# TensorE's second half of a head pair in another order: compressed transposes before prob's of step 2, next pair's logits before prob times V of step 2

## The diff under test

On TensorE, logits of step 2 go ahead of the q projections; the compressed transposes move from before the second convolution quarter to behind prob times V of step 1; the transposes of step 2 and the third quarter then go ahead of the first compressed product; the next pair's first logits move up ahead of prob times V of step 2; the second compressed product and the first two output projections come between the transposes of step 3 and its prob times V; the last convolution quarter goes behind that. Which matmul starts the bank's second half changes with it (`start=`), and `pv` of step 2 takes over the wait for the copy of the first half. ScalarE and DVE are put in an order that goes with it: on DVE, blocks 4 and 5 of `scores` go ahead of the compressed softmax's second part, and DVE copies one of the two turned banks of step 2.

```diff
@@ pv, comp_out (TensorE)
                 def pv(step):
-                    if step == 0:
-                        pe.wait_ge(o_evac, p * 2 + FREE_BANK)
+                    if step % 2 == 0:
+                        pe.wait_ge(o_evac, p * 2 + (step // 2 + FREE_BANK))
...
-                                                 start=(b == 0), stop=True, skip_group_check=True)
+                                                 start=(b == 0 or (b == 4 and c == 0)), stop=True, skip_group_check=True)
...
                 def comp_out(half):
-                    if half == 0:
-                        for b in range(2):
-                            pe.wait_ge(emptied[b], pr.ordinal(f"c{b}", PAIR_ITEMS if prep else LAST_ITEMS))
-                    else:
-                        pe.wait_ge(o_evac, p * 2 + (1 + FREE_BANK))
+                    for b in range(2):
+                        pe.wait_ge(emptied[b], pr.ordinal(f"c{b}", PAIR_ITEMS if prep else LAST_ITEMS))
...
-                              start=(half == 1), stop=(half == 0), skip_group_check=True).then_inc(comp_done, 1)
+                              start=False, stop=True, skip_group_check=True).then_inc(comp_done, 1)
@@ pair (TensorE)
                 turn_probs(0)
+                sims(p, s, 2)
                 if prep:
                     item("q0", project(0, 0))
                     item("q1", project(0, 1))
-                sims(p, s, 2)
-                if prep:
...
                 sims(p, s, 3)
-                comp_turn()
                 if prep:
                     conv(nx, 16, 32)
                 pv(1)
+                comp_turn()
+                turn_probs(2)
+                if prep:
+                    conv(nx, 32, 48)
                 comp_out(0)
-                turn_probs(2)
-                if prep:
-                    conv(nx, 32, 48)
+                if prep:
+                    sims(p + 1, nx, 0)
+                pv(2)
+                turn_probs(3)
                 comp_out(1)
-                pv(2)
                 y(0)
                 y(1)
-                turn_probs(3)
+                pv(3)
                 if prep:
                     conv(nx, 48, CBS).then_inc(conv_done, 1)
-                pv(3)
-                if prep:
-                    sims(p + 1, nx, 0)
                 y(2)
                 y(3)
@@ turned, pair (ScalarE)
-                    for sub in range(2):
+                    for sub in range(1 if step == 2 else 2):
...
+                turned(0)
+                if prep:
                     second_half("v1")
-                turned(0)
-                if prep:
-                    evac("q0")
                 act.wait_ge(cs_ready, p + 1)
                 act.activation(c_e[:], c_s[:], ACT.Exp).then_inc(ce_ready, 1)
                 if prep:
+                    evac("q0")
+                exps(p, 4)
+                if prep:
                     second_half("q1")
+                exps(p, 5)
+                if prep:
                     evac("t0")
-                exps(p, 4)
-                exps(p, 5)
                 turned(1)
-                evac("c0")
                 exps(p, 6)
                 exps(p, 7)
+                evac("c0")
                 turned(2)
+                if prep:
+                    exps(p + 1, 0)
                 turned(3)
                 if prep:
-                    exps(p + 1, 0)
                     exps(p + 1, 1)
@@ pair (DVE)
+                def turned_2():
+                    dve.wait_ge(pt_done, p * T + (6 + FREE_PT))
+                    dve.wait_ge(pv_done, p * T + (4 + FREE_PV))
+                    dve.tensor_copy(turned_o[:, 0, 1], p_pt[1][:]).then_inc(pt_evac, 1)
...
                 row_scale(2, 2)
+                scores(p, 4)
+                scores(p, 5)
                 dve.wait_ge(ce_ready, p + 1)
...
-                scores(p, 4)
                 if prep:
                     evac("t1")
-                scores(p, 5)
-                row_scale(4)
-                row_scale(5)
-                evac("c1")
+                row_scale(4, 2)
                 scores(p, 6)
                 scores(p, 7)
+                evac("c1")
+                turned_2()
+                row_scale(6, 2)
                 o_out(0)
-                row_scale(6, 2)
+                if prep:
+                    scores(p + 1, 0)
+                    scores(p + 1, 1)
                 y_add(0)
                 y_add(1)
+                o_out(1)
                 if prep:
                     conv_out(p + 1, pr.nxt, pr.nxt_use)
-                o_out(1)
-                if prep:
-                    scores(p + 1, 0)
-                    scores(p + 1, 1)
                 y_add(2)
                 y_add(3)
```

More of the change, by code:

```diff
@@ L659, in pair @@
                 pv(1)
-                comp_out(0)
+                comp_turn()
                 turn_probs(2)
@@ L663, in pair @@
                     conv(nx, 32, 48)
+                comp_out(0)
+                if prep:
+                    sims(p + 1, nx, 0)
+                pv(2)
+                turn_probs(3)
                 comp_out(1)
-                pv(2)
                 y(0)
                 y(1)
-                turn_probs(3)
+                pv(3)
                 if prep:
                     conv(nx, 48, CBS).then_inc(conv_done, 1)
-                pv(3)
-                if prep:
-                    sims(p + 1, nx, 0)
                 y(2)
@@ L824, in pair @@
                     evac("v0")
-                    second_half("v1")
                 turned(0)
                 if prep:
-                    evac("q0")
+                    second_half("v1")
                 act.wait_ge(cs_ready, p + 1)
@@ L999, in _ @@
             dve.wait_ge(gates, 2)
-            CCHAIN, LCHAIN = 8, 5
+            CCHAIN, LCHAIN = 8, 4
             def scores(p, b):
@@ L1085, in pair @@
                 dve.tensor_tensor(out=c_p[:, :, 1], in0=c_f[:], in1=c_p[:, :, 0], op=ALU.subtract).then_inc(pc_ready, 1)
-                scores(p, 4)
                 if prep:
                     evac("t1")
-                scores(p, 5)
-                row_scale(4)
-                row_scale(5)
-                evac("c1")
+                row_scale(4, 2)
                 scores(p, 6)
                 scores(p, 7)
+                evac("c1")
+                turned_2()
+                row_scale(6, 2)
                 o_out(0)
-                row_scale(6, 2)
-                y_add(0)
-                y_add(1)
-                if prep:
-                    conv_out(p + 1, pr.nxt, pr.nxt_use)
-                o_out(1)
                 if prep:
@@ L1104, in pair @@
                     scores(p + 1, 1)
+                y_add(0)
+                y_add(1)
+                o_out(1)
+                if prep:
+                    conv_out(p + 1, pr.nxt, pr.nxt_use)
                 y_add(2)
```

## The computation

```python
x = layernorm(inp)
# attention on rms_norm(x), 32 heads of 64, 1024 tokens
q, k, v = split(rms_norm(x) @ w_qkv)
kb = (k + k_pos) in blocks of 64 tokens;  vb = (v + v_pos) likewise
ck = einsum('bhnti,hoit->bhno', kb, kc_w) + kc_b     # compressed keys, one per block
cv = einsum('bhnti,hoit->bhno', vb, vc_w) + vc_b
comp  = softmax(q @ [mem_k, ck].T, masked) @ [mem_v, cv]
local = softmax(q @ k_window.T, masked to 128 back) @ v_window
cw = sigmoid(rms_norm(x) @ w_comb + b_comb)
attn = ((cw0 + cw1) * local + cw2 * comp) @ w_out
out = inp + attn + ffn(x)                            # ffn: ternary weights, exact gelu
```

## Where the time went without the edit

| what | value |
|---|---|
| median of 3 runs | 581.7 us (581.46 to 582.97) |
| the profiled execution's own time | 580.68 us |
| its span in the profile | 579.0 us |
| granted TensorE clock, mean | 0.982 |
| TensorE matmul busy | 531.0 us, 92% |
| TensorE weight load busy | 403.7 us, 70% |
| DVE busy | 395.4 us, 68% |
| ScalarE busy | 296.9 us, 51% |
| GpSimd busy | 175.8 us, 30% |
| one pair (304.5 to 335.1 us of the span) | 30.60 us |

### One profiled run, no edit

How to read it: one execution, slowest core, us unless ns; L and a number is a source line. 1 busy time by engine, 2 the same in 40 slices (tenths; PEclk the granted TensorE clock), 3 DMA queues, 4 the chain that set the end, 5 groups by cost and what they waited for, 6 DMA issues and landing times.

```text
span 579.0 us, 21264 instructions
## 1 busy us (share of the span) xinstructions
PE 531.0 (92%) x8966; PEld 403.7 (70%) x8966; DVE 395.4 (68%) x1258; ACT 296.9 (51%) x860; POOL 175.8 (30%) x236
## 2 busy tenths in 40 slices
PE   4687998899999999999999999999999999999965
PEld 4475885767677777777677767676777777776744
DVE  6866757485767767585858585868576675858563
ACT  1527636545464727274654555554646373636452
POOL 6691002415050414222232324140505142322131
PEclk9699999999999999999999999999999999999979
DMA  7900019361524435260708080716243342600002
GB/s 293 354 31 1 2 27 424 162 267 65 218 115 160 173 108 222 69 264 16 316 3 329 4 326 6 283 50 233 99 186 147 137 195 80 252 12 2 3 2 74
DMA packets 19679, 82.65 MB, mean 143 GB/s; under 512 B 4736, under 2 KB 8960, under 8 KB 11008
## 3 DMA queue, kind: packets, MB, share of 16 engines
q1 hardware_dynamic: 19584, 81.29, 35.9%
HBM read 80.24 MB, written 1.05 MB: 140 GB/s over the span
## 4 chain that ended last, share of the span: by engine, by line
PE 40%; DVE 39%; issue 11%; ACT 8%; DMA 1%; SPq 0%; DVEq 0%; ACTq 0%
DVE kvb L912 13%; PE bank L607 11%; PE bank L574 9%; PE bank L457 6%; DVE s_neg L1010 5%; ACT turned_o L795 4%; PE bank L564 4%; PE bank L542 3%; PE bank L597 2%; DVE acc L1047 2%; DVE turned_o L1052 2%; PE bank L586 2%; PE bank L439 1%; DVE c_p L1084 1%; DVE c_f L1082 1%
## 5 line engine op out<-in xcount | busy, mean ns | idle before, releaser
L392 POOL TENSOR_TENSOR prob_pad<-prob_pad,rloc 128x384 f32<-128x384 f32 (+1 forms) x128 | 100.4, 800 | 324.3 <-DVE rloc L1041 324.2
L779 ACT ACTIVATE prob_pad<-s_neg,ncol 128x192 f32<-128x192 f32 (+1 forms) x256 | 111.9, 438 | 52.7 <-DVE ncol L1010 51.2
L795 ACT COPY turned_o<-bank 128x512 f32<-128x512 f32 (+1 forms) x128 | 65.0, 560 | 65.0 <-PE bank L564 64.9
L439 PE MATMUL bank<-xr_h,pw_h 128*128 128x512 f32 x192 | 82.3, 429 | 9.9 <-ACT v_T L701 4.5
L912 DVE TENSOR_TENSOR kvb<-bank,pos_T 64x512 f32<-64x512 f32 x124 | 85.2, 687 | 3.7 <-PE bank L439 0.5
L1047 DVE TENSOR_TENSOR acc<-acc,bank 128x512 f32<-128x512 f32 x64 | 44.0, 688 | 56.0 <-PE bank L607 55.8
L1010 DVE CUSTOM_DVE_ANT_0 s_neg<-bank,mask_l 128x192 f32<-128x192 f32 (+1 forms) x256 | 75.0, 344 | 5.1 <-PE bank L542 1.6
L439 PE MATMUL bank<-xr_l,pw_h 128*128 128x512 f32 x192 | 75.9, 395 | 0.0
L439 PE MATMUL bank<-xr_h,pw_l 128*128 128x512 f32 x192 | 75.6, 394 | 0.0
L457 PE MATMUL bank<-conv_w,kvb 128*32 128x64 f32 x4096 | 70.7, 221 | 1.3 <-issue 1.3
L607 PE MATMUL bank<-out_w,turned_o 128*128 128x256 f32 x256 | 63.8, 392 | 3.2 <-DVE turned_o L1052 3.2
(11 more groups left out here) (156 smaller groups left out, 772.4 us busy)
## 6 DMA issues: line engine op xcount, KB each, us to landing
conv_w<-in_conv_dram SPq DMA_DIRECT2D x64, 1024.0 KB, 9.3
proj_w<-in_proj_dram SPq DMA_DIRECT2D x16, 384.0 KB, 3.7
raw<-in_w_dram SPq DMA_DIRECT2D x2, 1024.0 KB, 10.8
out_w<-in_L_attn_w_out_dram SPq DMA_DIRECT2D x16, 128.0 KB, 2.1
acc<-in_L_attn_inp_dram SPq DMA_DIRECT2D x4, 256.0 KB, 3.5
pos_T<-in_pos_dram SPq DMA_DIRECT2D x1, 1024.0 KB, 7.7
out_dram<-acc SPq DMA_DIRECT2D x4, 256.0 KB, 2.2
conv_b<-in_bias_dram SPq DMA_DIRECT2D x16, 16.0 KB, 12.1
```

What stands on the lines that cost most here:

```text
L392: pool.tensor_tensor(out=prob[:, b % 4, :, lo:KW], in0=prob[:, b % 4, :, lo:KW], in1=rloc[:, b].unsqueeze(2).broadcast_to([P, 2, KW - lo]) ...
L439: last = pe.matmul(ps[:], w[:, kt, j, :], x[:, kt, half * 512:half * 512 + 512], start=(n == 0), stop=(n == len(parts) - 1))
L779: act.activation(prob[:, b % 4, h, lo:KW], s_neg[:, b % 2, h, lo:KW], ACT.Exp, bias=ncol[:, b, h:h + 1], scale=-1.0, accum_out=lsum[:, b, ...
L795: act.copy(turned_o[:, 0, sub, lo:], p_pt[sub][:, lo:]).then_inc(pt_evac, 1)
```

## Timing with the edit

The edit saved 3.8% of the run time.

The changed kernel took 560.37 us (median, 557.84 to 562.33) where the kernel before took 582.34 us (581.46 to 583.37): a ratio of 0.9618, 95% interval 0.9585 to 0.9651, 22 us off. The profiled execution took 557.84 us, its span is 556.1 us where before has 579.0 us.

A forecast was written before the change was run, and what follows sets the result against it. TensorE was taken to bound the kernel: 1.15 us a pair won less 0.15 us of new wait, net 1.0 us, times 15 pairs gives 15 us off, so 567 us, range 562 to 575.

The forecast's parts named there:

- the five places: Waits at q projection (two), step 3's logits, step 3's prob times V, output projection: 1.15 us a pair won.
- The 2.01 us of loader idle: TensorE's weight loader stands idle 0.41, 0.27, 0.52, 0.30 and 0.51 us a pair; 1.15 us of it counted as won.
- the 0.85 us of matmul idle in a pair: TensorE's matmuls are busy 29.75 of 30.60 us a pair; only its own gaps, about 0.85 us, can be won.
- The new wait of 0.15 us: Step 2's prob times V waits for the copy of p_o's first half: some 0.15 us of new wait.
- the slower case: Later q eviction and p_o copy, each about 0.6 us late, hold TensorE every pair: about 584 us; slower, chance 0.04.
- the second q eviction, put behind one block of exponentials: Ahead of the transposes of v, which stand behind this eviction: it comes just in time; no size given.
- Net 1.0 us a pair: Gain per pair on TensorE: 1.15 us of waits won, less some 0.15 us of new wait.
- Times 15 pairs: Net 1.0 us counted for the 15 pairs that prepare a next one: 15 us.

The follow-up runs named there:

- the second half's reordering alone: Changed kernel with q projections put back ahead of step 2's logits and the old ScalarE and DVE orders there: 576.68 us, ratio 0.9883.
- the first half's reordering alone: Kernel before plus only step 2's logits ahead of the q projections and the ScalarE and DVE orders there: 569.3 us, ratio 0.9761.

## Afterwards

### Why the prediction was right in direction and missed its range

I had forecast 567 us, between 562 and 575, faster with a chance of 0.92. It came to 560.4 us, 22 us less than before and 1.6 us under the range.

**The main cause, as foretold in kind.** TensorE set the time, and in each pair it stood at places where it waited for ScalarE's or DVE's copy; the change puts other work there. The chain of waits went from 40% TensorE to 83%, and a pair from 30.64 to 29.17 us with the same matmuls. The larger share is not in the second half, for which the change is titled: with logits of step 2 ahead of the q projections and the ScalarE and DVE orders that go with it, and nothing else, the kernel took 569.3 us where before took 582.9; with the second half's reordering alone it took 576.7 us.

**That 1.15 us of the gaps at the five places would come back: right, a little low.** The places gave 0.35, 0.12, 0.35 and 0.21 us, and the wait ahead of the last output projections 0.23 us (the logits ahead of them took 0.93 us to their successor, and 0.70 us once no copy was waited for). That is 1.26 us. The 2.01 us of loader idle overstated it.

**That only the 0.85 us of matmul idle in a pair could be won: wrong.** The count of 1.15 us already went beyond it, and a pair gained 1.47 us. With the same matmuls, PE's busy time in a pair fell from 29.75 to 29.12 us. A matmul row can end behind the start of the next (the compressed product's lasts 0.50 us, and the projections start 0.34 us behind it), so a later start can hide in a row that counts as busy.

**The new wait of 0.15 us, for the copy of the first half of `p_o` ahead of prob times V of step 2: right.** The copy starts 0.53 us behind the compressed product (0.54 before), not 0.6 us late as the slower case had it. The next pair's first logits take 0.70 us, and prob times V of step 2 starts 0.86 us behind them: 0.16 us. With those logits put back behind the last convolution quarter the kernel took 571.4 us and a pair 29.88 us, since the wait stayed and the logits cost 0.70 us elsewhere.

**That the second q eviction, put behind one block of exponentials, would come just in time for the transposes of v: right.** The convolution quarter ahead of them took 1.03 us to its successor before and after.

**"Net 1.0 us a pair", the five places less the new wait: the failing term, mis-sized.** The usual pair gained 1.47 us. Of the difference 0.1 us is the five places just told. The other 0.34 us come from two neighbourhoods at which nobody waited for another engine, and of which the sum held nothing. Compressed transposes now stand next to step 2's transposes (1.22 us for both before, 1.09 after), and the second compressed product next to the output projections (2.36 us before, 2.15 after). That the second is the neighbourhood and not a wait is shown: with only the transposes of step 3 put between product and projections, a pair took 0.21 us more (29.38) and the kernel 563.8 us. Next to the product, the projections' weight loads begin 0.23 us ahead of their first matmul; behind the transposes they begin together with it. The first of the two, 0.13 us, was only read from the traces. I had read the gaps that carry an engine's name and passed over those marked "issue".

The Trainium skill's page "TensorEngine Tiling (Array Packing)", section Key Properties, has "Changing tiling mode (not just tile) drains the TensorE". The traces agree with it: the order with one change of array shape more, 128*128 to 64*128 and back, took 0.21 us more a pair, and in both neighbourhoods the change brings groups of like rows or shape together. No run changed the shape alone, so that the shape is the reason stays argued.

**"Times 15 pairs": the other term that was off.** The last of the 16 pairs, which prepares no next one, was counted as nothing. From its start to the end it went from 30.0 to 27.0 us. There no projections fill TensorE, so waits are longer: step 3's logits had waited 1.12 us for DVE and prob times V of step 3 1.17 us for ScalarE, and neither waits any more. In the kernel before, last pair, TensorE's timeline:

```profile
556.58 0.46 PE L564 MATMUL bank<-ident,prob_pad 64*128 64x64 f32 x8 [1.94 <-POOL prob_pad L392]
...
559.83 1.56 PE L542 MATMUL bank<-kqv 64*64 64x192 f32 x16 [1.12 <-DVE ncol L1010]
...
571.72 1.09 PE L574 MATMUL bank<-turned_o,kqv 128*64 128x128 f32 x16 [1.17 <-ACT turned_o L795]
```

The same groups in the changed kernel, and two waits that are new there:

```profile
536.61 0.46 PE L564 MATMUL bank<-ident,prob_pad 64*128 64x64 f32 x8 [1.94 <-POOL prob_pad L392]
...
538.91 1.56 PE L542 MATMUL bank<-kqv 64*64 64x192 f32 x16
...
543.78 0.50 PE L594 MATMUL bank<-pc_T,cv_bd 128*128 128x512 f32 x1 [0.73 <-ACT pc_T L702]
545.06 1.09 PE L574 MATMUL bank<-turned_o,kqv 128*64 128x128 f32 x16 [0.78 <-DVE turned_o L1051]
...
548.88 1.09 PE L574 MATMUL bank<-turned_o,kqv 128*64 128x128 f32 x16
```

The new ones are waits for ScalarE's copy of the compressed probabilities and for DVE's copy of `p_o`, ahead of which no next pair's logits stand here. With the first half's reordering alone the last pair took 28.7 us, with the second half's alone 29.8 us; with both it is 27.0. Part of that is the clock, which in the last pair falls to the lower level: before, the granted clock was 0.50 (1.2 of 2.4 GHz) over 558.5 to 565.0 us; after, it was 0.51 over 538.0 to 541.5. In both TensorE had stood 1.94 us for GpSimd shortly ahead of the fall, and before, the 1.12 us wait for DVE lies within that stretch. With the second half's reordering alone the clock was 0.50 over 10 us (552.5 to 562.5). How the 2.9 us split between waits and clock was not measured apart.

**The sum, put right.** 14 usual pairs at 1.47 us are 20.6 us, the first pair gave 0.5 (34.31 to 33.82), the last 2.9: 24.0 us. The trace has 22.9 (579.0 to 556.1): before, a few pairs were 0.1 to 0.3 us longer than usual, and after, one was 0.9 us longer (30.08), one 0.45 and one 0.14, so some 1 us went there.

### What to carry to other kernels

Where one engine is nearly full, list each of its groups from start to start in one steady round and compare each with the same group elsewhere in the round: that finds waits for other engines and dear handovers alike, while gaps with an engine's name find only the former. To hide a copy, put in front of its consumer some work that is ready and lasts as long as the copy takes, and expect nothing of work beyond that. When there is a choice, set groups of the same array shape next to each other (here one such place was worth 0.21 us a pair), and count the last round apart: here it had the longest waits.

### What the runs showed that I had not expected

- The same four groups of matmuls took 3.81 or 4.02 us by order alone, with no wait for another engine in either; the handover between the two groups at 128*128 is the cheap one (0.34 us against 0.42).
- Parts of one convolution quarter can stand still within its 64 matmuls. In the first pair of the changed kernel, the third quarter paused for 2.27 us halfway. In the one pair that took 30.08 us, the second and third quarters took 1.27 and 1.42 us to their successors in place of 1.03, and the last output projections then waited for DVE's copy; together that is its 0.9 us. One of its pauses, in the loads of the third quarter, is the second row:

```profile
109.24 0.65 PE L457 MATMUL bank<-conv_w,kvb 128*32 128x64 f32 x32 [2.27 <-issue]
...
314.33 0.71 PEld L457 LDWEIGHTS bank<-conv_w,kvb 128*32 128x32 f32 x45 [0.26 <-issue]
```

Before, the first pair had a gap of 0.62 us right ahead of one quarter and a pause of 0.63 us within the next. They stand behind no engine and no semaphore that the profile shows; what they are stays open.
